# Two scratch placements and one reordered ScalarE step in the second routing stage of a macaron block kernel

**Profiler page.** One profiled execution on the slowest core, in us unless ns is written; L12 is line 12 of the kernel. 1 busy time (PEld: TensorE's weight loads), 2 busy tenths in 40 slices (PEclk: granted clock), 3 DMA queues, 4 the chain that ended last, 5 costly groups with the idle time before them and its releaser, 6 DMA issues.

```text
span 459.4 us, 9998 instructions
## 1 busy us (share of the span) xinstructions
PE 404.0 (88%) x2636; PEld 316.4 (69%) x2637; DVE 307.4 (67%) x761; ACT 240.0 (52%) x575; POOL 277.8 (60%) x262
## 2 busy tenths in 40 slices
PE   8779999999995998989979889984799999999940
PEld 6359999999994343434335346671499999999930
DVE  4824555555554967999989999999455555555516
ACT  4535444444434656686765867434454444444404
POOL 2167777777433252688685787765377777776330
PEclk9769999999997799999979999987699999999985
DMA  7942111112103200000000000001111111112026
GB/s 262 374 158 82 49 50 45 45 44 44 31 21 93 93 0 0 2 0 1 0 0 0 0 1 0 1 1 53 57 53 44 47 44 51 45 44 37 22 55 227
DMA packets 11964, 25.03 MB, mean 54 GB/s; under 512 B 3485, under 2 KB 4260, under 8 KB 11936
## 3 DMA queue, kind: packets, MB, share of 16 engines
q1 hardware_dynamic: 6944, 15.38, 9.5%
q0 software_dynamic: 4992, 9.32, 7.4%
HBM read 17.34 MB, written 8.26 MB: 56 GB/s over the span
## 4 chain that ended last, share of the span: by engine, by line
PE 65%; DVE 13%; ACT 7%; DMA 5%; issue 4%; POOL 4%; SPq 0%; POOLq 0%; ACTq 0%; DVEq 0%
PE ps L835 30%; PE ps L860 15%; PE ps L970 7%; DVE ring_space L1344 3%; DMA ring_space<-expert_rows 2%; ACT shared L705 2%; DVE stats L1097 2%; PE ps L830 2%; ACT ps L697 2%; POOL shared L486 2%; PE ps L957 2%; PE ps L951 2%; PE ps L903 1%; DMA xg<-xn_rows,get_i 1%; POOL rstd L398 1%
## 5 line engine op out<-in xcount | busy, mean ns | idle before, releaser
L835 PE MATMUL ps<-xT,w_now 128*128 128x128 f32 x1248 | 154.1, 277 | 0.8 <-ACT xT L574 0.7
L835 PEld LDWEIGHTS ps<-xT,w_now 128*128 128x128 f32 x1248 | 147.3, 194 | 1.4 <-ACT xT L574 1.1
L1226 DVE TENSOR_TENSOR hidden<-ps,hidden 128x256 f32<-128x256 f32 x156 | 58.9, 419 | 94.6 <-PE ps L835 94.6
L591 ACT ACTIVATE hidden<-ps 128x256 f32<-128x256 f32 x156 | 51.4, 381 | 111.2 <-PE ps L835 111.1
L434 POOL DMA_INDIRECT expert_rows<-ysb,put_i x78 | 79.9, 1024 | 46.5 <-DVE ysb L1234 30.1
L426 POOL DMA_INDIRECT xg<-xn_rows,get_i x78 | 80.6, 1034 | 45.1 <-issue 21.2
L486 POOL TENSOR_TENSOR shared<-ring_space,shared 128x512 f32<-128x512 f32 x64 | 81.9, 1287 | 35.5 <-DVE ring_space L1344 29.6
L860 PE MATMUL ps<-w_down,hidden 128*128 x624 | 82.1, 275 | 0.0
L970 PE MATMUL ps<-shared,consts 128*128 128x512 f32 x128 | 71.7, 644 | 7.6 <-POOL shared L486 7.4
L860 PEld LDWEIGHTS ps<-w_down,hidden 128*128 128x128 f32 x624 | 75.7, 192 | 0.2
L705 ACT COPY shared<-ps 128x512 f32<-128x512 f32 x64 | 37.6, 587 | 35.5 <-DVE ring_space L1344 18.2
(11 more groups left out here) (161 smaller groups left out, 410.6 us busy)
## 6 DMA issues: line engine op xcount, KB each, us to landing
w_gate_up<-in_experts SPq DMA_DIRECT2D x8, 512.0 KB, 8.6
xn_rows<-xn SPq DMA_DIRECT2D x8, 256.0 KB, 4.0
w_down<-in_experts SPq DMA_DIRECT2D x1, 2048.0 KB, 11.9
ring_space<-expert_rows SPq DMA_DIRECT2D x4, 512.0 KB, 5.9
xg<-xn_rows,get_i POOLq DMA_INDIRECT x78, 2.6
expert_rows<-ysb,put_i POOLq DMA_INDIRECT x78, 2.3
x<-in_x_rows SPq DMA_DIRECT2D x4, 256.0 KB, 4.5
ring_space<-expert_rows SPq DMA_DIRECT2D x4, 256.0 KB, 3.5
```

Source lines behind the costliest of these rows:

```text
L591: nc.scalar.activation(gelu[:, slot % 2, half], ps[:, GATE_BANK[slot % 2], half], ACT.Gelu).then_inc(gelu_done, 1)
L835: m = pe.matmul(ps[:, bank, f * P:(f + 1) * P], w_now[:, slot % W_SLOTS, first + f * P:first + (f + 1) * P], xT[:, slot % X_SLOTS, :], sta ...
L1226: dve.tensor_tensor(hact[:, slot % H_SLOTS, half], ps[:, UP_BANK[slot % 2], half], gelu[:, slot % 2, half], ALU.mult).then_inc(hact_done, 1)
```

**Timings so far.**

| what | value |
|---|---|
| median of 3 runs | 460.02 us (457.85 to 460.93) |
| span of the profiled execution | 459.4 us |
| TensorE busy | 404.0 us (88%) |
| VectorE busy | 307.4 us (67%) |
| GpSimd busy | 277.8 us (60%) |
| ScalarE busy | 240.0 us (52%) |

**Computes.**

```python
x = x + 0.5 * ffn(layernorm(x), gate_w, gate_up_w, down_w)
x = x + mamba(layernorm(x), ...)
x = x + 0.5 * ffn(layernorm(x), gate_w, gate_up_w, down_w)

def ffn(h, gate_w, gate_up_w, down_w):       # 8 experts, 2 per row
    probs = softmax(h @ gate_w.T)
    topw, sel = top_k(probs, 2); topw = topw / sum(topw)
    combine = sum(one_hot(sel, 8) * topw[..., None], axis=1)
    gate, up = split(einsum('th,efh->etf', h, gate_up_w))
    out = einsum('etf,ehf->eth', up * gelu(gate), down_w)
    return einsum('eth,te->th', out, combine)
```

**Modification.** The four scratch tensors of the second route lie in PSUM: the raw rows and the equality mask in bank 7, the places and the masked rows in bank 6. The first route keeps its places. On ScalarE `row_ids(1)` stands ahead of `normalise(2, 3)` (the last of the four groups) and not behind it; groups 0, 1 and 2 keep their order.

```diff
+RAW_AT, HIT_AT, RANK_AT, OTHERS_AT = (7, 2 * C * E), (7, 3 * C * E), (6, 0), (6, C * E)
...
-        raw_rows = sb("raw_rows", [P, C, E])
...
+        def in_psum(bank, at):
+
+            return ps[:, bank, at:at + C * E].rearrange("p (c e) -> p c e", e=E)
...
-            for g in range(GROUPS):
+            for g in range(GROUPS - 1):
                 normalise(2, g)
             row_ids(1)
+            normalise(2, GROUPS - 1)
             second_weight(1)
...
-                rows = raw_rows[:] if l else ps[:, LOGITS_BANK, 0:C * E].rearrange("p (c e) -> p c e", e=E)
+                rows = in_psum(*RAW_AT) if l else in_psum(LOGITS_BANK, 0)
+                hit, rank, others = ((in_psum(*HIT_AT), in_psum(*RANK_AT), in_psum(*OTHERS_AT)) if l else
+                                     (at_best[:], place[:], second_lg[:]))
...
-                    chain(dve.tensor_tensor(at_best[:], rows, spread(best[:, k], 2, shape), ALU.is_equal))
-                    chain(dve.tensor_tensor(place[:], at_best[:], spread(consts[:, K_ORDER:K_ORDER + E], 1, shape), ALU.mult))
-                    chain(dve.tensor_reduce(first[:], place[:], AX.X, ALU.min))
-                    chain(dve.tensor_tensor(top[:, k], place[:], spread(first[:], 2, shape), ALU.is_equal))
+                    chain(dve.tensor_tensor(hit, rows, spread(best[:, k], 2, shape), ALU.is_equal))
+                    chain(dve.tensor_tensor(rank, hit, spread(consts[:, K_ORDER:K_ORDER + E], 1, shape), ALU.mult))
+                    chain(dve.tensor_reduce(first[:], rank, AX.X, ALU.min))
+                    chain(dve.tensor_tensor(top[:, k], rank, spread(first[:], 2, shape), ALU.is_equal))
...
-                chain(dve.scalar_tensor_tensor(out=second_lg[:], in0=top[:, 0], scalar=FAR, in1=rows,
+                chain(dve.scalar_tensor_tensor(out=others, in0=top[:, 0], scalar=FAR, in1=rows,
                                                op0=ALU.mult, op1=ALU.add))
-                take(second_lg[:], 1)
+                take(others, 1)
...
-                chain(dve.tensor_tensor(raw_rows[:], row_part[:], out_part[:], ALU.add))
+                chain(dve.tensor_tensor(in_psum(*RAW_AT), row_part[:], out_part[:], ALU.add))
```

**Effect.** The edit saved 0.77% of the run time.

| | median us | range | runs |
|---|---|---|---|
| before | 459.47 | 456.3 to 461.29 | 17 |
| changed | 456.1 | 452.57 to 457.89 | 17 |

The ratio is 0.9923, with a 95% interval of 0.9904 to 0.9943: 3.5 us less, between 2.6 and 4.4. The forecast was 456.9, and 3.15 us less; of the 0.8 us between 456.9 and 456.1, 0.55 is the kernel before, whose median is 459.47 here and was 460.02 ahead of the prediction. A second comparison, with 12 runs of the changed kernel, gave 0.9923 (0.9896 to 0.995).

The account below looks back on a forecast made before the run. The chain through the second routing stage to the second layer's first gather was taken to bound the gain, with VectorE's route at its head. 1.8 + 1.35 = 3.15 us off 460.0 gave 456.9, range 455.1 to 459.2.

Parts of the forecast that it names:

- The place: Second routing stage, other engines waiting: a microsecond won there reaches the end if it reaches the second layer's first gather.
- The PSUM part: Second route on VectorE: four instructions stretched by GpSimd's additions are freed; 1.8 of 3.16 us reach the next link.
- the cap: End of GpSimd's last output addition, 310.16, limits how much earlier the statistics start: 1.8 us rather than 3.16.
- PSUM's own price: Cost of twelve VectorE instructions up to `picked` touching PSUM: taken as nothing, at most 0.46 us.
- The upper bound of 76 ns: Most that each of six VectorE writes to PSUM should cost, taken from ScalarE's exponentials, 696 against 620 ns.
- the estimate of 0.7 us: Cost of eleven PSUM reads in the second route by the skill's page; statistics would gain about 0.5, not 1.8 us.
- The room of 0.4 us: Second route: delay `picked` can take, 307.19 to 307.6, before the gain shrinks because it meets GpSimd's third addition.
- TensorE's prefix sums hidden: TensorE's sums after `picked`, held by eight clock keepers, end about 308.6; VectorE wants them only at 311.9.
- The ScalarE part: `row_ids` ahead of group 3: indices 2.3 us earlier, but the last store becomes the late link, so 1.35 us arrive.
- The first rival: More idle time before the second layer's first transpose, 1.3 us, drops TensorE's clock; costs 1.0 us, 457.9; chance 0.23.
- The third rival: VectorE instructions with one PSUM and one SBUF input wait for GpSimd too; only 1.35 us gained, 458.7; chance 0.03.
- the fourth: PSUM makes the second route longer than the waits shed; slower from 0.38 us each, 461.5 at 0.5; chance 0.03.

Follow-up runs that it names:

- ldiff_later: Changed kernel with `ldiff_raw` put behind the first two groups of statistics; first transpose 24.25 us behind the raw rows' start, 24.32 in the changed kernel.
- hold_additions: Kernel before, scratch in SBUF, GpSimd's four output additions held until `picked` is made; first transpose 27.80 us behind the raw rows' start, 0.3 later than before.
- late_picked: Changed kernel with two extra 128x128 VectorE additions (0.65 us) behind the raw rows' sum; first transpose 25.55 us behind that sum's start, 1.23 later.
- no_keepers: Changed kernel without the eight clock keepers before the second layer's first transpose; first to fourth transpose took 7.31 us against 5.03.
- psum_only: Changed kernel with ScalarE's old order, only scratch in PSUM; ratio 0.9952 to before, first transpose 25.63 us behind the raw rows' start.
- rows_before_two: Changed kernel with `row_ids` ahead of groups 2 and 3, not only 3; first transpose 25.84 us behind the raw rows' start, 1.5 later.

**Why the prediction was right.**

- **The place.** That every microsecond of the stage reaches the end held. The stage is 3.18 us shorter, the medians 3.4, the forecast was 3.15; from the first transpose to that of the last tile both kernels take 101.8 us.
- **The PSUM part, 1.8 us.** Measured 1.79 at group 1's statistics, 1.87 at the first transpose with this part alone. The route itself lost the whole 3.1 us, as foreseen, and the step that kept the sum from 3.16 + 1.35 = 4.5 was asking which instructions still have two SBUF inputs. `ldiff_later` shows the cap from the other side.
- **PSUM's own price, nothing.** It is not quite nothing. From the raw rows to `picked` 3.95 us, against 3.89 in `hold_additions`, out of SBUF with no GpSimd beside: 0.06 us, 5 ns for each of the twelve instructions. The six that write PSUM take 295 to 299 ns rather than 291 to 293, the four reductions that read it 291 rather than 286, and the other readers nothing more. The upper bound of 76 ns was far off, and so was the estimate of 0.7 us from the Trainium skill's page "VectorE: DVE Perf Modes", section "The TRN2 errata — SBUF-src ops pay a fixed extra latency per instruction": at this shape the runs do not bear it out. The room of 0.4 us before the third addition was kept, and `late_picked` shows what lies beyond it: 1.2 us lost for 0.65 put in. The room belongs to the late phase; in the early one `picked` meets the third addition anyhow, but the additions end 1.3 us earlier there.
- **TensorE's prefix sums hidden.** They began at 306.92, held by the clock keepers, and were over at 307.7, 2.6 us ahead of their reader.
- **The ScalarE part, 1.35 us.** Measured 1.35 alone. The store took the indices' place 0.84 us behind them (0.9 forecast); landing took 2.34 us as in the earlier trace rows.
- **The first rival, the clock.** It did not happen in the profiled executions: the clock stayed at 1.00. The idle time was 0.90 us rather than 1.3, because the 14 clock keepers took 4.65 us rather than 4.31 (the clock rose later), but that this is the reason is not shown: in three other kernels the clock stayed up after 1.41 to 2.69 us. The likeness to the first layer's 1.53 us, for which the rival had its chance, was no measure, so that it stayed away is in part luck. Where the clock does fall, the price of 1.0 us was too low: 2.3 us in `no_keepers`, after 3.27 us of idle time. 456.9 + 2.3 = 459.2 would have used up the whole range.
- **The third rival** (one PSUM and one SBUF input wait too) and **the fourth** (0.38 us an instruction) fall with the 0.29 and 0.30 of the timeline.
- **What was not foreseen.** The additions' distance from the route differs between executions by 1.1 us, with TensorE's clock during `through_w_out`. The forecast took the one phase of the profiled execution for granted. The changed kernel's route came out alike in both, as `psum_only`, `rows_before_two` and `no_keepers` show with one execution each; for the kernel before, the early phase was never seen, so that the forecast holds there too is not shown.

**What to carry to other kernels.**

A VectorE instruction with two SBUF inputs waits, however small it is itself, for a GpSimd instruction with two SBUF inputs of 128x512 that is running; put one of its inputs in PSUM, and it doesn't, for about 5 ns an instruction at 128x128. Before you count the whole stretch as a gain, go on down the stream to the next instruction with two SBUF inputs: it will do the waiting in the place of the freed one until GpSimd's last instruction ends. And where a reorder takes a link off a chain, look up when the next of the semaphores waited for is raised; here a store 2 us off the chain took it over, and of 2.3 us won at the indices 1.35 arrived.

**What the runs showed of the hardware that was not expected.**

- Two such VectorE instructions back to back get a turn each: GpSimd's next instruction goes ahead of the second (`neg_mean` 1.12 and `var_e` 1.29 us in `hold_additions`, 1.09 and 1.24 us for `picked` and `ldiff_raw` in `late_picked`).
- Not every GpSimd instruction makes them wait. `yrstd`, over 128x4, takes 1.01 us, and a VectorE sum with two SBUF inputs (`row_part<-row_part,out_gate`, 128x128) took 0.29 beside it (changed kernel, 300.86 within 300.40 to 301.41).
- It goes the other way too, by the look of it. In the second stage of the kernel before and of the changed one, `rstd` of the last group takes 1.50 us beside VectorE's one-hot tables and 1.01 to 1.02 for the three groups before it, and its `shift` takes 0.56 rather than 0.20 to 0.39. In the kernel before that `rstd` and the `shift` behind it are on the chain of waits. That VectorE is the cause is not shown.
- TensorE's clock stayed at 1.00 through 2.69 us of idle time in `rows_before_two` and fell within 3.27 us in `no_keepers`. Once down it stayed at 0.50 for over 6 us there, the last 5 of them with TensorE busy all the time.
- A 256 KB store, 2.34 us from issue to landing in the changed kernel, took 3.14 in `rows_before_two`.
